# One 4 MB transfer a row tile in two slots, in place of two of 2 MB in four

**Trace summary.** The page is one execution under the profiler, slowest core; times in us unless marked ns, Lnnn a source line. Parts: engine busy times, 40 slices in busy tenths (PEclk is TensorE's granted clock), DMA queues, the critical chain, the costliest instruction groups (busy, mean ns, idle before and its releaser), DMA issues.

```text
span 824.8 us, 2994 instructions; the slowest of 8 cores (822.8 to 824.8 us)
## 1 busy us (share of the span) xinstructions
PE 353.9 (43%) x618; PEld 153.1 (19%) x618; DVE 338.0 (41%) x478; ACT 258.9 (31%) x300; POOL 320.4 (39%) x403
## 2 busy tenths in 40 slices
PE   0253253243323513315544253525344353888646
PEld 0121121111111101102211121212111111333435
DVE  2434334332442434335444444334533444545445
ACT  1323223322332322223333333323432333534432
POOL 5553653643624264666631443144224323220000
PEclk9966766756666758666567766676767577799988
DMA  9999999999999999999999999999999999999995
GB/s 271 341 345 338 340 346 334 345 343 342 342 344 346 341 339 346 342 344 344 348 344 341 343 342 344 343 340 347 339 345 345 344 342 346 346 344 347 341 344 188
DMA packets 23204, 278.33 MB, mean 337 GB/s; under 512 B 2577, under 2 KB 2962, under 8 KB 3730
## 3 DMA queue, kind: packets, MB, share of 16 engines
q1 hardware_dynamic: 23186, 278.15, 98.6%
HBM read 277.09 MB, written 1.05 MB: 337 GB/s over the span
## 4 chain that ended last, share of the span: by engine, by line
DMA 87%; DVE 9%; POOL 2%; issue 1%; SPq 0%; PE 0%; POOLq 0%; DVEq 0%
DMA chunk<-adj_rows 87%; DVE parts L420 8%; POOL lane_sums L320 1%; POOL lane_sums L319 1%; DVE x_own L473 0%; POOL h_own L304 0%; SPq L246 0%; DVE stats L408 0%; POOL root L344 0%; SPq L235 0%; POOL rstd L277 0%; PE banks L542 0%; POOLq L84 0%; DVE newton_row L427 0%; DVE meanvar L412 0%
## 5 line engine op out<-in xcount | busy, mean ns | idle before, releaser
L483 PE MATMUL banks<-t_tiles,dh 128*128 128x512 f32 x416 | 293.3, 871 | 439.4 <-ACT dh L387 439.4
L420 DVE TENSOR_REDUCE parts<-chunk 128x1 f32<-128x2048 f32 (+2 forms) x115 | 256.4, 2229 | 381.3 <-DMA chunk<-adj_rows 381.1
L355 ACT ACTIVATE chunk<-chunk 128x2048 f32<-128x2048 f32 (+2 forms) x115 | 214.3, 1864 | 395.5 <-DMA chunk<-adj_rows 395.2
L483 PEld LDWEIGHTS banks<-t_tiles,dh 128*128 128x128 f32 x416 | 114.2, 289 | 617.3 <-issue 617.3
L344 POOL TENSOR_TENSOR root<-total,minus_half 128x1 f32<-128x1 f32 x56 | 31.0, 554 | 265.9 <-DVE total L466 265.4
L299 POOL TENSOR_SCALAR var_eps<-meanvar 128x2 f32<-128x2 f32 x32 | 7.3, 228 | 197.0 <-DVE meanvar L412 196.8
L387 ACT ACTIVATE dh<-x_ring,scale 128x256 f32<-128x256 f32 x52 | 26.4, 508 | 150.4 <-DVE scale L442 150.4
L320 POOL TENSOR_TENSOR lane_sums<-lane_sums,t_tiles 128x1024 f32<-128x1024 f32 x28 | 65.5, 2341 | 2.2
L319 POOL TENSOR_TENSOR lane_sums<-lane_sums,t_tiles 128x1024 f32<-128x1024 f32 x28 | 65.6, 2343 | 1.0 <-DMA t_tiles<-adj_cols 0.2
L304 POOL TENSOR_SCALAR x_ring<-x_ring,meanvar 128x256 f32<-128x256 f32 x56 | 63.7, 1146 | 2.9
L427 DVE TENSOR_SCALAR newton_row<-root,total 128x1 f32<-128x1 f32 x56 | 15.3, 273 | 85.2 <-POOL root L344 85.2
(11 more groups left out here) (47 smaller groups left out, 109.1 us busy)
## 6 DMA issues: line engine op xcount, KB each, us to landing
chunk<-adj_rows SPq DMA_DIRECT2D x111, 2048.0 KB, 25.5
t_tiles<-adj_cols SPq DMA_DIRECT2D x28, 1024.0 KB, 31.0
x_ring<-x_rows SPq DMA_DIRECT2D x7, 1024.0 KB, 26.7
t_own<-adj_cols SPq DMA_DIRECT2D x4, 1024.0 KB, 33.2
x_own<-x_rows SPq DMA_DIRECT2D x1, 1024.0 KB, 34.0
chunk<-adj_rows SPq DMA_DIRECT2D x1, 1024.0 KB, 19.3
out_rows<-x_own SPq DMA_DIRECT2D x3, 256.0 KB, 2.6
chunk<-adj_rows SPq DMA_DIRECT2D x1, 512.0 KB, 20.1
```

The source lines that it names most:

```text
L355: nc.scalar.activation(rows, rows, ACT.Copy, accum_out=part_of(tile, 2 * i + 1)).then_inc(act_summed, 1)
L420: nc.vector.tensor_reduce(part_of(tile, 2 * i), chunk_of(n)[:, 0:half], AX, ALU.add).then_inc(dve_summed, 1)
L483: last = nc.tensor.matmul(m_ps[:, IH * f + k, :], features[:, P * f:P * f + P], t_of(tile)[:, BANK * k:BANK * k + BANK], start=start, stop ...
```

**Timings so far.**

- median of 3 runs: 827.61 us (827.49 to 827.66)
- span of the profiled execution: 824.8 us
- DMA queue of SyncE: 98.6% of 16 engines' span, 278.15 MB
- mean rate over the span: 337 GB/s
- packets: 23,204
- PE, DVE, ACT, POOL busy: 43%, 41%, 31%, 39%
- chain that ended last: DMA 87%, DVE 9%, POOL 2%

**Reference program.**

```python
h = jnp.maximum(_layernorm(x, axis=-1), 0.0)       # x: 8192 x 256, float32
adj_hat = adj + jnp.eye(8192)                       # adj: 8192 x 8192, float32
d = 1.0 / jnp.sqrt(adj_hat.sum(axis=1))
norm_adj = d[:, None] * adj_hat * d[None, :]
return x + (norm_adj @ h) @ W.T + b                 # W: 256 x 256
```

**Patch.** A chunk is now a whole row tile: 128 x 8,192, 4 MB, 32 KB a partition, in two slots; the memory for chunks stays the same. The sums keep their split, so DVE and ACT now sum 128 x 4,096 each. Loads of t_tiles and x are issued behind the row tile's one chunk. The last row tile comes in five pieces of 4,096, 2,048, 1,024, 640 and 384 columns in one slot; before, it was a chunk of 4,096 and four pieces of 2,048, 1,024, 640 and 384.

```diff
-CHUNK = 4096
-LAST_PIECES = [(CHUNK // 2, CHUNK // 4, CHUNK * 5 // 32, CHUNK * 3 // 32)]
+CHUNK = N
+LAST_PIECES = [(4096, 2048, 1024, 640, 384)]
 WIDTHS = [[CHUNK] * (N // CHUNK)] * (FT - 1) + [[CHUNK] * (N // CHUNK - 1) + [w for s in LAST_PIECES for w in s]]
 CHUNKS = [(tile, sum(w[:i]), width) for tile, w in enumerate(WIDTHS) for i, width in enumerate(w)]
 FIRST_CHUNK = [sum(map(len, WIDTHS[:tile])) for tile in range(FT + 1)]
-CHUNK_SLOTS = 4
+CHUNK_SLOTS = 2
...
-                if n != FIRST_CHUNK[tile] + 1:
+                if n != FIRST_CHUNK[tile]:
                     continue
```

**Outcome.** Run time went up by 0.81%.

The changed kernel takes 835.03 us (832.61 to 836.04), the kernel before 827.63 us on the same chip, each the median of four runs: ratio 1.0081, 95% interval 1.0066 to 1.0096. It is slower, and lies above the predicted range.

The account below looks back on a forecast made before the run. The prediction took the DMA engines to bound the kernel from start to end. From 827.6 us it subtracted 5 us for fewer packets, with nothing for gaps or the end, giving 822.5 us, range 814 to 830.

Parts of the forecast that it names:

- The gaps: Between DMA transfers: some 7.5 us of work still queued when a slot is freed covers the next issue, so no loss.
- The rate: While DMA engines are busy: 7,900 fewer packets give back 10 us if packet cost explains 0.6%; half counted, 5 us.
- DMA bounds the kernel: DMA engines limit the kernel from start to end, with share 1.00 at 341 to 345 GB/s mid-run.
- SyncE's waits for dh: On SyncE, at most 5.6 us, after the whole chunk is already queued, so they cost nothing.
- The end: Behind the last piece: the last row tile keeps its sizes, so the tail stays about 10 us.
- The rival: Sixteen DMA engines drift apart; leading ones run dry some 0.1 us at each of 56 row tiles: 833 us; slower 0.18.

**Why the prediction was wrong.**

**The main cause.** The changed kernel is 0.81% slower (835.0 against 827.6 us), mostly because POOL holds DVE for up to 14.8 us, while only two slots stand between DVE and the DMA queue. What DVE waits for is the root, POOL's power of the row sum, from which DVE makes the scale before it sums the next chunk. With one chunk a row tile, the layer-norm statistics come after the whole sum, so POOL's normalising and adding of t_tiles, which stand ahead of the root in its program, begin only when the row sum is done. DVE's wait for the root grew from 85.2 to 208.6 us in all. At the worst, two row tiles took 32.1 us of this loop, whose transfers (9.4 MB) need 27.4 us at 344 GB/s; the queue ran dry, and from 320 to 420 us the rate fell from 344 to 326.5 GB/s (median of the cores), 5.1 of the 7.4 us. Making the root first on POOL brought the rate back to 343 to 345 GB/s and left the kernel 0.30% above the one before; computing the statistics ahead of the sum, with POOL untouched, left it 0.37% above. It takes both: the long wait put into the kernel with four slots cost 0.08% (-0.05 to 0.21%), not clear of nothing.

**The gaps.** The prediction said that with some 7.5 us of work still queued when a slot comes free, the next issue is covered. This step failed. It put the sum at the moment of landing, so that a slot would be free 4.5 us after it. That holds where DVE stands idle for the transfer, and the one piece of the chain that the prediction looked at, around 500 us, was such a place. From 340 to 410 us the chain ran through DVE and POOL alone, and DVE came out of its waits for POOL with landed data in front of it. The size that matters is the longest time from landing to a free slot: at the worst place a row tile landed at 366.9 us and its slot came free at 383.2 us, 16.3 us later, by when the queue had moved almost all that was left in it (the other 4 MB and 1 MB of t_tiles, about 15 us at 344 GB/s). The kernel before already had waits for the root of 9.3 us at the longest, more than 7.5, and they cost it nothing (with the root first it takes the same time, ratio 1.0002): its four slots keep about 16 us queued, an estimate from three transfers of 2 MB at 343 GB/s less a sum. The waits could be read beforehand from DVE's list. What the change did to the wait, from 9.3 to 14.8 us, follows from where the statistics stand in DVE's program once a row tile has one chunk.

**The rate.** The prediction said that 7,900 fewer packets give back up to 10 us, and counted 5. This term failed as well: nothing came back. The price was drawn from a 0.6% difference between two stretches, smaller than the scatter that the prediction itself named. From 420 to 800 us, behind the bad stretch, the queue moved 344.1 GB/s, before 343.6 (medians of the cores). The mean packet of 32 KB took 1,529 to 1,543 ns in the changed kernel (means of the eight cores); before, one of 16 KB took 763 to 767 ns and one of 8 KB 374 to 382 ns: the time goes with the bytes. Splitting every 4 MB chunk into two transfers, 23,186 packets in place of 15,266, left the kernel at a ratio of 1.0077 against 1.0081. The Trainium skill, "DMA: Bandwidth & Descriptors", section "Why small descriptors are slow (HBM only)", has a fixed cost of some three cycles a packet, which weighs 27% at 256 bytes. The traces show nothing of it at 8 KB and above, where the time of a packet goes with its bytes; no run here moved much of its data in packets that small.

**What held.** DMA bounds the kernel: in the windows outside the bad stretch the DMA share is 1.00 at 341 to 345 GB/s in both kernels. With the engines busy all the time and the rate the same for packets of 16 and 32 KB, larger transfers had nothing clear to gain, and a gap could only cost. The Trainium skill, "DMA: Bandwidth & Descriptors", section "Bandwidth", gives each of two streaming cores of an HBM domain about 358 GB/s; the 343 measured here is 4% below it. SyncE's waits for dh cost nothing, as forecast, though the longest grew from 5.6 to 11.9 us: with four slots and the statistics last it was 11.9 us too, at a ratio of 1.0008.

**The end.** The prediction said that the last row tile comes in the same sizes, so that the tail stays as it is. A smaller miss. The end went from 9.1 to 10.5 us (median of the cores). The second-last row tile is now summed in one 4.4 us step after it has landed whole, so PE's products of it come later (on the slowest core they begin 5.2 us ahead of the last row sum's total, before 7.9), and the sixteen products of m_t with W behind them (3.6 us) were still running when the last operand was ready. With these sixteen moved one row tile earlier, on top of the root first, the end took 9.3 us; with the root first alone it took 10.5.

**The rival.** The prediction's strongest way to slower, engines drifting apart and running dry a little at each of the 56 row tiles, gives a like time, 833 us. That nearness is luck: most of the loss is in one stretch of 100 us and not spread over all row tiles.

**What stays open.** With the root first and the shorter end the kernel is still 0.21% (0.09 to 0.32%) above the one before, about 1.7 us. It is not in the end, which takes 9.3 us, and 9.2 in the kernel with four slots and the root first on the same chip. The last row sum's total begins later, at 814.9 against 813.3 us, and from 420 to 800 us the queue moved 343.4 against 344.1 GB/s (medians of the cores, one execution each). A transfer of 4 MB may be slightly slower than two of 2 MB: with two slots and two transfers a chunk the queue moved 344.9 GB/s there. But on the first chip the changed kernel's 344.1 stood against 343.6 before. So this rival is not shown and not excluded; the root first together with two transfers a chunk, which could tell, was not run.

**What to carry to other kernels.**

Hold the depth of a queue of slots against the longest time from a landing to the free slot anywhere in the run, the consumer's waits for other engines included, and not against the length of the consumer's work. Fewer and larger chunks take half of the places away where an engine in program order can slip in other work; look at what stood between the two halves, and at who waits for it. A difference between two windows that is smaller than the scatter of the slices is no price.

**What the runs showed of the hardware.**

From 8 to 32 KB a packet, the time of a packet was in proportion to its bytes within 2% (about 378, 765 and 1,535 ns), with all 16 engines busy. And a DMA share of 0.94 to 0.97 over 100 us already stood for 6 to 8% less data: 317 GB/s at 0.94 with two transfers a chunk, 324 at 0.97 in the changed kernel, 345 at 1.00 in the kernel before (their slowest cores). So in this stretch the share understated the loss, and the GB/s beside it was the row to read.
